# Empty expert slots: left out by the bound of the indirect transfer, or given a row of their own

### What does this kernel compute?

```python
scores = softmax(xf @ gate_w.T)
_, sel = top_k(scores + expert_bias, 2)
order = argsort(sel_flat, stable=True)          # tokens sorted by expert
token_idx = order // 2
routed = xf[token_idx] * top_scores_sorted[:, None]
# for expert e: out += (silu(xe @ w1[e]) * (xe @ w3[e])) @ w2[e]      HIDDEN = 352
out = zeros_like(xf).at[token_idx].add(routed_out)
...
x = x + 0.5 * ffn(layernorm(x))
x = x + attn(layernorm(x))      # 16 heads of 8, rotary, causal linear attention
x = x + 0.5 * ffn(layernorm(x))
```

### Which lines change?

The scratch tensors lose their extra rows, the zero rows are no longer stored, and `row_from`, the copy of the indices that was clipped for the gather, is gone. The index of an empty slot, still beyond the 2,048 rows, now lies outside the bound of both transfers, and such rows are left out with no error (`oob_is_err=False`). The ring `xs` is cleared once at the start; later an empty slot holds what its place in the ring had before.

```diff
-    rows_scr, y_scr = ([nc.dram_tensor(f"{n}_scr{b}", [ROWS_ID + tiles * P, D], F32).ap() for b in range(BATCH)]
-                       for n, tiles in (("rows", 1), ("y", NT)))
+    rows_scr, y_scr = ([nc.dram_tensor(f"{n}_scr{b}", [ROWS_ID, D], F32).ap() for b in range(BATCH)] for n in ("rows", "y"))
...
-            sp.wait_ge(S["zero_w"], 1)
-            for b in range(BATCH):
-                sp.dma_start(rows_scr[b][ROWS_ID:ROWS_ID + P], zeros[:, :]).then_inc(S["zeroed"], 16)
...
             g.wait_ge(S["fixed"], 6)
+            g.memset(xs[:, :, :], 0.0).then_inc(S["xs_zero"], 1)
...
-                        g.wait_ge(S["zeroed"], 16 * BATCH)
+                        g.wait_ge(S["xs_zero"], 1)
...
                     g.indirect_dma_start(xs[:, n % RING, :], None, rows_scr[b],
-                                         bass.IndirectOffsetOnAxis(ap=row_from[:, b, j:j + 1], axis=0),
-                                         bounds_check=ROWS_ID + P - 1).then_inc(xs_in[n % RING], 16)
+                                         bass.IndirectOffsetOnAxis(ap=row_i[:, b, j:j + 1], axis=0),
+                                         bounds_check=ROWS_ID - 1, oob_is_err=False).then_inc(xs_in[n % RING], 16)
...
                 g.indirect_dma_start(y_scr[b], bass.IndirectOffsetOnAxis(ap=row_i[:, b, j:j + 1], axis=0),
-                                     y_sb[:, b, j, :], None, bounds_check=ROWS_ID + NT * P - 1).then_inc(y_out[b], 16)
+                                     y_sb[:, b, j, :], None, bounds_check=ROWS_ID - 1, oob_is_err=False).then_inc(y_out[b], 16)
...
-                link(v.tensor_tensor(row_i[:, b, :], row_diff[:, :], c_["empty"], ALU.add))
-                v.tensor_scalar(row_from[:, b, :], row_i[:, b, :], c_["empty"][:, 0:1], None, ALU.min).then_inc(S["row_ok"], 1)
+                v.tensor_tensor(row_i[:, b, :], row_diff[:, :], c_["empty"], ALU.add).then_inc(S["row_ok"], 1)
```

More of the change, by code:

```diff
@@ L279, in macaron @@
         row_i = sb("row_i", [P, BATCH, NT], I32)
-        row_from = sb("row_from", [P, BATCH, NT], I32)
         expert_i = sb("expert_i", [P, BATCH, NT], I32)
@@ L317, in macaron @@
         PARTS = YT[:, D:D + 2 * H * VW]
-        names = """consts_in gate_in bias_in up_w_in down_w_in attn_w_in zero_w zeroed fixed score_ok lane_ok lanes_ok ids_ok row_ok gate_tr gate_ok
+        names = """consts_in gate_in bias_in up_w_in down_w_in attn_w_in zero_w xs_zero fixed score_ok lane_ok lanes_ok ids_ok row_ok gate_tr gate_ok
             logits_ok shifted_ok expo_ok picked_ok rank_ok
```

### Where does the old version spend its time?

How to read it: one execution, slowest core, us unless ns; L and a number is a source line. 1 busy time by engine, 2 the same in 40 slices (tenths; PEclk the granted TensorE clock), 3 DMA queues, 4 the chain that set the end, 5 groups by cost and what they waited for, 6 DMA issues and landing times.

```text
span 416.8 us, 6812 instructions
## 1 busy us (share of the span) xinstructions
PE 328.4 (79%) x1789; PEld 248.5 (60%) x1789; DVE 229.5 (55%) x814; ACT 174.1 (42%) x433; POOL 257.4 (62%) x253
## 2 busy tenths in 40 slices
PE   0823999999857989887753699989677899999960
PEld 0821777888645757665542376666555587787750
DVE  2791673222362898985674549898756722332213
ACT  1242585565523323233650333333137556555530
POOL 1205677777786777773227276876764377777760
PEclk9999999999988999999955789999899899999995
DMA  8951133111510000000044000000011411521115
GB/s 218 334 121 57 46 103 96 52 52 48 148 45 20 26 20 20 19 21 13 20 120 139 14 19 13 28 13 14 25 33 33 121 44 52 172 76 52 53 45 157
DMA packets 33091, 28.16 MB, mean 68 GB/s; under 512 B 3864, under 2 KB 29984, under 8 KB 33056
## 3 DMA queue, kind: packets, MB, share of 16 engines
q1 hardware_dynamic: 18848, 11.46, 10.0%
q0 software_dynamic: 5888, 12.07, 9.7%
q10 hardware_dynamic: 8320, 4.19, 3.6%
HBM read 16.31 MB, written 11.40 MB: 66 GB/s over the span
## 4 chain that ended last, share of the span: by engine, by line
PE 45%; POOL 18%; issue 13%; DVE 11%; DMA 8%; ACT 4%; POOLq 0%; SPq 0%; ACTq 0%; DVEq 0%
PE bank L564 19%; PE bank L583 11%; POOL kv L452 6%; PE bank L597 5%; POOL xs L420 4%; POOL y_scr L429 4%; DMA xs<-rows_scr,row_from 3%; PE bank L628 3%; PE bank L513 2%; PE bank L593 2%; POOL roped L442 2%; DMA back<-y_scr 2%; DVE xn L868 1%; DMA consts_sb<-consts 1%; DVE at_lane L971 1%
## 5 line engine op out<-in xcount | busy, mean ns | idle before, releaser
L564 PE MATMUL bank<-w_sb,turned 128*128 x368 | 136.5, 494 | 7.7 <-ACT silu L750 2.8
L420 POOL DMA_INDIRECT xs<-rows_scr,row_from x92 | 96.0, 1044 | 51.3 <-issue 20.7
L429 POOL DMA_INDIRECT y_scr<-y_sb,row_i x92 | 94.6, 1028 | 50.1 <-ACT y_sb L757 24.2
L998 DVE TENSOR_TENSOR hid<-silu,bank 128x352 f32<-128x352 f32 x92 | 47.6, 518 | 101.6 <-PE bank L564 98.8
L583 PEld LDWEIGHTS bank<-w_sb,turned 128*128 128x128 f32 x552 | 77.6, 200 | 23.0 <-issue 8.4
L564 PEld LDWEIGHTS bank<-w_sb,turned 128*128 128x128 f32 x368 | 66.7, 201 | 40.5 <-issue 19.9
L583 PE MATMUL bank<-w_sb,turned 128*128 x552 | 82.1, 287 | 5.3 <-ACT turned L763 3.1
L763 ACT ACTIVATE turned<-bank 128x512 f32<-128x512 f32 (+2 forms) x98 | 55.9, 571 | 36.9 <-PE bank L593 19.9
L750 ACT ACTIVATE silu<-bank 128x352 f32<-128x352 f32 x92 | 42.6, 463 | 33.7 <-PE bank L564 30.6
L757 ACT ACTIVATE y_sb<-bank 128x128 f32<-128x128 f32 x92 | 25.4, 276 | 69.9 <-PE bank L583 69.7
L597 PE MATMUL bank<-consts_sb,hid 128*128 128x128 f32 x276 | 47.5, 283 | 0.0
(11 more groups left out here) (102 smaller groups left out, 318.0 us busy)
## 6 DMA issues: line engine op xcount, KB each, us to landing
rows_scr<-rows ACTq DMA_DIRECT2D x8, 512.0 KB, 3.3
back<-y_scr SPq DMA_DIRECT2D x16, 256.0 KB, 3.9
w_sb<-in_L_ffn_w_dram SPq DMA_DIRECT2D x2, 1408.0 KB, 10.6
xs<-rows_scr,row_from POOLq DMA_INDIRECT x92, 2.6
y_scr<-y_sb,row_i POOLq DMA_INDIRECT x92, 2.3
x_sb<-in_L_attn_x_dram SPq DMA_DIRECT2D x4, 256.0 KB, 4.2
w_sb<-in_L_ffn_w_dram SPq DMA_DIRECT2D x2, 512.0 KB, 11.1
out_dram<-x_sb SPq DMA_DIRECT2D x8, 128.0 KB
```

The lines of the kernel that those rows point to most:

```text
L420: g.indirect_dma_start(xs[:, n % RING, :], None, rows_scr[b], bass.IndirectOffsetOnAxis(ap=row_from[:, b, j:j + 1], axis=0), bounds_check= ...
L429: g.indirect_dma_start(y_scr[b], bass.IndirectOffsetOnAxis(ap=row_i[:, b, j:j + 1], axis=0), y_sb[:, b, j, :], None, bounds_check=ROWS_ID ...
L564: pe.matmul(up_bank[:, 0:HID], turned[:, i % 2, HC * P:], w[:, bass.ds(expert[i], 1), :], start=True, stop=True).then_inc(S[done], 1)
L998: v.tensor_tensor(hid[:, i % 2, 0:HID], silu[:, i % 2, :], UP3[:, 0:HID], ALU.mult).then_inc(S["hid_ok"], 1)
```

### How long did it take before?

| | |
|---|---|
| median of 3 runs | 417.05 us (416.43 to 420.75) |
| the profiled execution | 418.62 us, span 416.8 us |
| mean granted TensorE clock | 0.937 |
| PE busy | 328.4 us (79%) |
| GpSimd (POOL) busy | 257.4 us (62%) |
| VectorE busy | 229.5 us (55%) |
| ScalarE busy | 174.1 us (42%) |
| the chain that ended last, by engine | PE 45%, POOL 18%, issue 13%, DVE 11%, DMA 8%, ACT 4% |
| the queue of the indirect transfers | 5,888 packets, 12.07 MB, 9.7% of 16 engines |
| PE waits for gathered rows | 15.3 us in 5 waits |
| starts of PE's up-projections, first expert layer | 100.00, 102.30, 104.60 us |
| POOL idle before the first `rstd` at 9.34 us | 8.16 us |

### Did it help?

New time over old: 0.9896, so faster.

| | before | after |
|---|---|---|
| median of 20 runs each | 418.02 us (415.40 to 421.06) | 413.54 us (412.15 to 417.14) |
| the profiled execution | 418.62 us, span 416.8 us | 413.61 us, span 411.8 us |
| mean granted clock, profiled | 0.937 | 0.946 |
| POOL busy | 257.4 us | 256.4 us |
| PE busy | 328.4 us | 323.5 us |

The ratio is 0.9896, with a 95% interval of 0.9868 to 0.9923: 1% faster, 4.5 us. Every ratio here leaves out the executions that lay over 1.5% above the fastest of their kernel (one of 24 of the kernel before, one of the ten with only the scatters changed), so it can differ by 0.001 from the ratio of the two medians.

What follows compares the result with a forecast made beforehand. The prediction took PE and GpSimd in turn as the bound where the change acts; 0.24 us for the conversion and an estimated 1.5 us for landings made 1.7 us, so 415.3 us, range 404.5 to 421 us.

Steps and rivals of the forecast that it cites:

- The time of one instruction hardly moves, as both kernels compare each index with a bound: On GpSimd, the time of a gather or scatter, mean 1,044 and 1,028 ns before, would likeliest stay nearly unchanged.
- About 0.3 us at each of five landings: Five landings that PE waits for, of a median 2.6 us, would each save about 0.3 us, an estimated 1.5 us.
- 0.24 us for the conversion: Removing one VectorE conversion ahead of the first gather would save its 0.24 us.
- The memset is free: The added memset of xs on GpSimd would cost nothing, since GpSimd waits 8.16 us there anyway.
- The way to the slower side: 184 GpSimd instructions, each 0.15 us longer: 430 us; 0.05 us longer: 421 us; chance of over 1% slower 0.20.
- about half: Of 27.6 us added on GpSimd by 184 instructions 0.15 us longer, about half would show on the chain.

### Why was the prediction right, and where it was wrong?

The kernel went from 418.02 to 413.54 us (ratio 0.9896, 0.9868 to 0.9923); 415.3 us was predicted, with 404.5 to 421 us as the range. The number held and its reasons held in part. It held with some luck: a gain of 1.7 us was forecast and 4.5 us were measured, and the forecast was taken off a median of three runs (417.05 us) that was 1 us below the one of twenty. The chance of faster by over 1%, where the ratio lies by a hair, had been put at 0.35, and that of within 1% at 0.45.

- **The main cause is not that empty slots are left out.** It is the request (`oob_is_err=False`) not to report rows out of bounds, which came with them: with it alone put on both transfers, and all 2,944 slots still moved, the kernel took 414.53 us against 418.39 us (ratio 0.9908, 0.9869 to 0.9946). With a memset of 0.12 us put ahead of each gather besides, which left the gathers 2.65 us apart, it took 415.29 us (0.9931, 0.9901 to 0.9961). The request shortens each of the 92 gathers by 12 ns (1,044 to 1,032) and each of the 92 scatters by 9 ns (1,028 to 1,019), on full tiles and on empty ones alike.
- **How much of the gain this explains.** GpSimd's time sets the pace in both expert rounds and in the attention chunks. With a memset of 0.46 us before each gather the gathers stood 0.32 us further apart, 29.4 us in all, and the kernel took 438.4 us, 23.9 us more: 0.81 us per us. The 1.9 us that the request takes off GpSimd are then worth 1.6 us, as an estimate, and the traces show about 1.3 us where the granted clock was 0.97 or more. The measured 4.5 us are more, and so are the 3.9 us of the request alone (2.3 us at the lower end of its interval).
- **The rest is not settled.** It goes with the request on the gathers: with the whole change made on the gathers alone the kernel took 415.37 us (0.9898, 0.9852 to 0.9944), on the scatters alone 417.65 us (0.9987, 0.9946 to 1.0028). But GpSimd's pace was the same in both, 76.95 and 76.96 us from scatter 1 to scatter 29 against 77.02 us before, so something else than that pace makes a part of the gain, by the medians the larger one; no run isolates it. A smaller share of time at the lower clock, over the whole kernel, is not it: the mean granted clock was 0.945 over 24 timed runs of the kernel before and 0.945 over 10 of the kernel with the request alone.
- **Single traces cannot settle it.** Two executions of the unchanged kernel before differ by 3.8 us in span (416.8 and 413.0), and 4.1 us of it arise between 181 and 249 us. PE was busy 10.9 of the 22 us from 208 to 230 us in one and 9.7 in the other, at a granted clock of 0.50 and 0.61, and from 230 to 247 us the clock was 0.78 in one and 1.00 in the other, so that only the first spent a part of that stretch at 1.2 GHz instead of 2.4. The 5.0 us between the first spans of the two kernels shrink to 0.1 us between the second ones; but the second execution of the kernel before was faster than any of its 20 timed ones, and the gain itself stands on the medians. Whether shorter instructions on GpSimd also make such stretches rarer, or let them fall where they cost less, was not shown.
- **"The time of one instruction hardly moves, as both kernels compare each index with a bound"**: right that it does not follow the rows left out (a gather of 128, of 3 and of no rows took 1.02, 1.02 and 1.03 us), wrong in taking the 1% that moved as nothing. This term had been set to zero and was worth 1.3 to 1.6 us; it is the step that failed. The two forms of the instruction were taken for one, although the diff changes the form on every transfer.
- **"About 0.3 us at each of five landings"**, 1.5 of the 1.7 us: not shown, and not by this way. The tiles that land sooner are the empty ones (2.1 to 2.2 us instead of 2.5 to 2.7), and from 61 to 222 us, where all empty tiles of the first layer pass, PE waits for no gather. Of its 14.5 us of waits in the kernel after 13.9 us come at the starts of the two expert rounds, for tiles full of rows. PE's wait for gathered rows was 15.3 and 16.6 us in the two traces before, 14.5 and 14.4 us after, and 14.2 us with the request alone, where no row is left out. The Trainium skill, "DMA: Bandwidth & Descriptors", section "Anatomy of one DMA — SWDGE (gpsimd) path", puts most of a transfer's fixed 2 us down to the receipt of the last write, and adds the bytes at 436 GB/s; by that, as an estimate, leaving out 30% of 64 KB gives 0.05 us, and all 64 KB 0.15 us. The median landing of 2.6 us, the same before and after, agrees; the empty gathers gained more, 0.4 us.
- **"0.24 us for the conversion"**: right. From the addition that makes the index to the first gather it took 1.40 us in both traces of the kernel before and 1.14 us in both of the kernel after. Where the first gather begins varies more than that, 33.8 to 33.9 us before and 33.5 to 33.9 us after.
- **The memset is free**: right. The clearing of the ring took 0.95 us at 7.5 us, ahead of the first use of GpSimd for the norms.
- **The way to the slower side**, that leaving rows out makes the instruction longer: no run shows it. Its price was too low, too: "about half" of added time on GpSimd was to show, and 0.81 of it did.

With the removed zero rows and conversion put back, the kernel took 415.14 us (0.993, 0.989 to 0.9969): they are not the main cause, and may be a part of up to 1.6 us.

### What carries over to other kernels?

When a change makes a transfer smaller, look first at what the issuing engine spends on it and whether that depends on the size: here an indirect transfer costs GpSimd 1.02 to 1.04 us whether it moves 128 rows or none, so the rows are not the lever on this engine; the form of the instruction is, a little. Put the flag alone on the kernel before the work is built around it; here it gave most of the gain without a cleared ring or new bounds. Ask also which transfers get smaller, and whether anybody waits for those. And before a difference of one trace to another is explained, take a second trace of the unchanged kernel and compare distances in stretches where the granted clock is nearly full (0.97 or more here) in both.

### What did the runs show of the hardware?

- A row left out still leaves something to move. 896 slots, two sequences, two layers and two directions make 7,168 rows of 512 bytes, 3.67 MB; the queue moved 3.64 MB less. The packets of the queue stayed at 5,888, and the page's packets under 512 B rose from 3,864 to 4,718. The megabytes are rounded to 0.01, so 506 to 509 of a row's 512 bytes are gone.
- An indirect transfer with the flag `oob_is_err=False` is shorter on GpSimd than one without it, whatever it leaves out: gathers by 12 to 14 ns (from 1,044 to between 1,030 and 1,032), scatters by 6 to 10 ns (from 1,028 to between 1,018 and 1,022). One without the flag beside others with it is not (1,031 ns for the scatters when only the gathers had it). Behind a memset of 0.46 us the gathers with the flag took 1,040 ns.
- A gather whose 128 rows are all left out lands 0.4 us sooner: 2.1 to 2.2 us instead of 2.5 to 2.7 us in the five gathers of the first attention.
- The 0.30 us that POOL stands idle between two indirect transfers is not lost to other work: a memset of 0.12 us went into it at no cost (gathers 2.65 us apart with and without), one of 0.46 us cost 0.32 us.
